# Deformable layer: a 25-shift dense part with far taps listed and gathered, instead of 49 shifts

### What does this kernel compute?

```python
xf = x.transpose(0, 2, 3, 1).reshape(N, P, C)          # x is group-normalised before
val = xf @ w_value + b_value
om = (xf @ w_off + b_off).reshape(N, P, G, OM)
offset = om[..., :2 * K].reshape(N, P, G, K, 2)
mask = om[..., 2 * K:3 * K]
sy = base_y[None, :, None, :] + offset[..., 1]
sx = base_x[None, :, None, :] + offset[..., 0]
...
for dy, dx, wgt in ((0, 0, (1 - ty) * (1 - tx)), (0, 1, (1 - ty) * tx), (1, 0, ty * (1 - tx)), (1, 1, ty * tx)):
    iy, ix = (y0i + dy, x0i + dx)
    acc = acc + gather(iy, ix) * (wgt * valid(iy, ix))[..., None]
out = (acc * mask[..., None]).sum(axis=3)
out = out.reshape(N, P, C) @ w_out + b_out
...                                                     # batch norm
return out * jax.nn.sigmoid(out)
```

### What was edited?

The dense part keeps 25 shifts (-2 to 2), which hold offsets up to one, in 9 groups of three or two shifts. The offsets and masks of a unit are computed four units ahead (those of units 1 to 3 in unit 0), kept in a DRAM tensor and loaded back for their unit by DMA. VectorE searches each row of a unit for the largest offsets (up to three are listed). Per image a chain of small steps numbers the listed taps (up to 128), gathers their offsets and masks and the four corners of the raw input by indirect DMA, computes their output, and TensorE adds it to the output sum of each unit with a one-hot matrix of positions. The flag for the wide pass now tells of a tap that did not fit in the lists, and is reduced two units before the end.

```diff
-REACH_NEAR = 2
+REACH_NEAR = 1
 NCL = 2 * REACH_NEAR + 1
 SPAN = REACH_NEAR + 1
+NSETS = 2 * SPAN + 1
 VW = WW + SPAN
 HROWS = HH // 2 + 2 * SPAN
+FAR = 3
+SLOTS = 4 * FAR
...
-    return 0 if s == -SPAN else 1 if s == -SPAN + 1 else 4 if s == SPAN else 3 if s == SPAN - 1 else 2
+    return s + SPAN
...
-        SIZES = [2, 3, 2, 2] * 5 + [2, 2]
+        SIZES = [3] * 7 + [2, 2]
         NGR = len(SIZES)
         G_FIRST = [sum(SIZES[:g]) for g in range(NGR + 1)]
...
         def prepared(U, t):
 
-            nxt = U + 1 < NU
-            if t in (3, 6, 42):
-                return [("o", U + 1, (1, 0, 2)[(3, 6, 42).index(t)])] * nxt
-            if t in (9, 12) and (t - 9) // 3 < len(pieces(U)):
-                return [("v",) + pieces(U)[(t - 9) // 3]]
-            return [("b", 1)] * (U == 0 and t == 45)
+            items = []
+            if U == 0 and t < 9:
+                items.append(("o", 1 + t // 3, KINDS[t % 3]))
+            if U == 0 and t == 8:
+                items.append(("b", 1))
+            if t in (9, 11, 13) and U + 4 < NU:
+                items.append(("o", U + 4, KINDS[(t - 9) // 2]))
+            v = (15, 18) if U == 0 else (5, 7)
+            if t in v and v.index(t) < len(pieces(U)):
+                items.append(("v",) + pieces(U)[v.index(t)])
+            b, u = divmod(U, 4)
+            if u == 3 and b + 1 < NB and t in (19, 23):
+                items.append(("c", b + 1, (19, 23).index(t)))
+            c = (12, 15, 22, 23, 24) if U == 0 else (-1, -1, 10, 12, 16)
+            if u == 0 and t in c:
+                items.append(("c", b, c.index(t)))
+            return items
 
         prep = [("b", 0), ("o", 0, 1), ("o", 0, 0)] + [("v",) + z for z in FIRST_PIECES] + [("o", 0, 2)]
         order = list(prep)
...
+            def spill_unit(U):
+                b, u = divmod(U, 4)
+                for kind in KINDS:
+                    sp.wait_ge(pp_used, 1 + USE["o", U, kind] + 1)
+                    if U == 0:
+                        sp.dma_start(parked[b][kind, :, :, u, :], halves((OX[:, :], OY[:, :], MK[:, 0, :])[kind])).then_inc(spilled_first, 16)
+                    else:
+                        k = staged(U, kind)
+                        sp.dma_start(parked[b][kind, :, :, u, :], halves(STG[:, k % 2, :])).then_inc(spilled[k % 2], 16)
+
+            def reload_unit(U):
+                b, u = divmod(U, 4)
+                for kind in KINDS:
+                    spills_done(sp, U, kind)
+                if U == 1:
+                    sp.wait_ge(spilled_first, 1 + 3 * 16)
+                sp.wait_ge(hy_ready, 1 + U * NCL)
+                sp.dma_start(halves(OY[:, :]), parked[b][1, :, :, u, :]).then_inc(oy_loaded, 16)
+                sp.wait_ge(hx_ready, 1 + U * NCL)
+                sp.dma_start(halves(OX[:, :]), parked[b][0, :, :, u, :]).then_inc(ox_loaded, 16)
+                if U >= 2:
+                    sp.wait_ge(hym, 1 + (U - 1) * NCL)
+                sp.dma_start(halves(MK[:, U % 2, :]), parked[b][2, :, :, u, :]).then_inc(mk_loaded[U % 2], 16)
+
+            spill_unit(0)
+            spill_unit(1)
+            reload_unit(1)
+            spill_unit(2)
+            spill_unit(3)
+            for U in range(NU):
+                if U + 4 < NU:
+                    spill_unit(U + 4)
+                if U + 2 < NU:
+                    reload_unit(U + 2)
...
             def mask_hat(U, cy):
-                pool.wait_ge(pp_used, 1 + USE["o", U, 2] + 1)
+                if U == 0:
+                    pool.wait_ge(pp_used, 1 + USE["o", U, 2] + 1)
+                else:
+                    pool.wait_ge(mk_loaded[U % 2], 1 + 16 * ((U + 1) // 2))
                 pool.wait_ge(hy_ready, 1 + U * NCL + cy + 1)
-                pool.tensor_tensor(HY[:, cy, :], HY[:, cy, :], MK[:, :], ALU.mult).then_inc(hym, 1)
+                pool.tensor_tensor(HY[:, cy, :], HY[:, cy, :], MK[:, U % 2, :], ALU.mult).then_inc(hym, 1)
...
+            def gather_offsets(b):
+
+                pool.wait_ge(rows_ready, 1 + b + 1)
+                for U in range(4 * b, 4 * b + 4):
+                    for kind in KINDS:
+                        spills_done(pool, U, kind)
+                for i in range(3):
+                    pool.indirect_dma_start(OE[:, i:i + 1], None, spill[b], bass.IndirectOffsetOnAxis(ap=RI[:, i:i + 1], axis=0)).then_inc(offsets_in, 16)
+
+            def gather_corners(b):
+
+                pool.wait_ge(corners_ready, 1 + b + 1)
+                for c in range(4):
+                    pool.indirect_dma_start(XC[:, c, :], None, d["x_tokens"], bass.IndirectOffsetOnAxis(ap=IX4[:, c:c + 1], axis=0)).then_inc(corners_in, 16)
+
             mask_hat(0, 0)
             for U in range(NU):
                 for cls in range(NCC):
-                    if U and cls == 9:
+                    if U and cls == 6:
                         add_out(U - 1)
+                    if U == 1 and cls == 1:
+                        gather_offsets(0)
+                    if U == 1 and cls == 3:
+                        gather_corners(0)
+                    if U and U % 4 == 0 and cls == 5:
+                        gather_offsets(U // 4)
+                    if U and U % 4 == 0 and cls == 7:
+                        gather_corners(U // 4)
+                    if U == NU - 2 and cls == 7:
+                        pool.wait_ge(far_max, 1 + 1)
+                        pool.partition_all_reduce(RMA[:, :], RM1[:, :], P, bass.bass_isa.ReduceOp.max).then_inc(flag_sem, 1)
                     cy, cx = divmod(cls, NCL)
...
+            ev = Chain(v, ev_step)
+
+            def find_far(U):
+
+                u = U % 4
+                v.wait_ge(pp_used, 1 + USE["o", U, 0] + 1)
+                ev(v.tensor_tensor(FM[:, :], FM[:, :], FX, ALU.max))
+                ev(v.max(BIG[:, u, :], FM[:, :]))
+                ev(v.max_index(WHERE[:, u, :], BIG[:, u, :], FM[:, :]))
+                v.tensor_copy(AT_F[:, u * FAR:u * FAR + FAR], WHERE[:, u, 0:FAR]).then_inc(ev_done, 1)
+
+            def rank_far(b):
+
+                ev(v.tensor_scalar(IS_FAR[:, :].rearrange("p (u j) -> p u j", j=FAR), BIG[:, :, 0:FAR], 1.0, None, ALU.is_gt))
+                v.wait_ge(ev_done, 1 + 4 * b + 4)
...
+            CHAIN_FIRST = {11: rank_far, 13: select_far, 16: locate, 18: corners, 21: gather_sum, 24: event_values}
+            CHAIN_BEFORE = {18: rank_far, 20: select_far}
+            CHAIN_WITHIN = {0: locate, 4: corners, 8: gather_sum, 14: event_values}
+
+            find_far(0)
             for U in range(NU):
+                b, u = divmod(U, 4)
                 for t in range(NSH):
                     product(U, t)
                     add(U, t)
-                    if U == 0 and t == 12:
+                    if U == 0 and t == 0:
                         group_scale(1, NB)
-            v.wait_ge(over, 1 + 2 * NU)
+                    if U == 0 and t in (2, 5, 8):
+                        find_far(1 + t // 3)
+                    if t == 17 and U + 4 < NU:
+                        find_far(U + 4)
+                    if U == 0 and t in CHAIN_FIRST:
+                        CHAIN_FIRST[t](0)
+                    if U and u == 0 and t in CHAIN_WITHIN:
+                        CHAIN_WITHIN[t](b)
+                    if u == 3 and b + 1 < NB and t in CHAIN_BEFORE:
+                        CHAIN_BEFORE[t](b + 1)
+                    if U == NU - 3 and t == 2:
+                        v.tensor_reduce(RM1[:, :], FLG[:, :, :].rearrange("p b c -> p (b c)"), AX.X, ALU.max).then_inc(far_max, 1)
+            v.wait_ge(flag_sem, 1 + 1)
             end = Chain(v, flag_step)
-            v.tensor_reduce(RM1[:, :], RA[:, :], AX.X, ALU.max).then_inc(over_done, 1)
-            v.wait_ge(flag_sem, 1 + 1)
             end(v.tensor_scalar(RM1[:, :], RMA[:, :], 0.0, None, ALU.is_gt))
             end(v.tensor_copy(far_flag, RM1[:, :]))
 
...
             def keep_offsets(U, kind):
+
                 z = ("o", U, kind)
-                a.wait_ge(pp_used, 1 + USE["b", min(U // 4, 1)] + 1)
-                if kind == 2 and U:
-                    a.wait_ge(hym, 1 + U * NCL)
+                b = U // 4
+                a.wait_ge(pp_used, 1 + USE["b", min(b, 1)] + 1)
+                src, bias = wp[:, PAIR[z] % 3, :, :].rearrange("p s n -> p (s n)"), BC[:, 2 + kind, b:b + 1]
+                if U == 0:
+                    dst = (OX[:, :], OY[:, :], MK[:, 0, :])[kind]
+                else:
+                    k = staged(U, kind)
+                    dst = STG[:, k % 2, :]
+                    if kind == 1:
+                        a.wait_ge(ev_done, 1 + U)
+                    if k >= 2:
+                        a.wait_ge(spilled[k % 2], 1 + 16 * (k // 2))
+                    if kind == 0 and U >= 5:
+                        a.wait_ge(proj, 1 + (U - 4) * NGR)
                 a.wait_ge(pp_ready, 1 + USE[z] + 1)
```

(160 more changed lines are left out.)

119 lines of the change are left out of this document (88 added, 31 removed).

### Where does the old version spend its time?

The page is one execution under the profiler, slowest core; times in us unless marked ns, Lnnn a source line. Parts: engine busy times, 40 slices in busy tenths (PEclk is TensorE's granted clock), DMA queues, the critical chain, the costliest instruction groups (busy, mean ns, idle before and its releaser), DMA issues. The chain is left out here.

```text
span 7789.4 us, 98217 instructions
## 1 busy us (share of the span) xinstructions
PE 6353.9 (82%) x36650; PEld 2224.0 (29%) x36650; DVE 6320.0 (81%) x12662; ACT 5460.1 (70%) x3944; POOL 2080.9 (27%) x1955
## 2 busy tenths in 40 slices
PE   8999999977887699897777777778777877777887
PEld 3333333323443244343221112222222222222223
DVE  7899898976764677578887778899888889888996
ACT  4233332214554555345999999999999999999996
POOL 6777777730001366465000000000000000001002
PEclk9999999978888799999999999999999999999998
DMA  1000000001000000000000000000000000000000
GB/s 53 1 1 1 1 1 1 1 7 29 24 25 10 9 1 1 3 1 7 1 1 1 1 1 1 1 1 1 12 1 1 1 1 1 12 1 1 1 1 22
DMA packets 19014, 45.65 MB, mean 6 GB/s; under 512 B 5736, under 2 KB 7530, under 8 KB 17515
## 3 DMA queue, kind: packets, MB, share of 16 engines
q1 hardware_dynamic: 18538, 39.33, 1.6%
HBM read 14.14 MB, written 8.39 MB: 3 GB/s over the span
## 5 line engine op out<-in xcount | busy, mean ns | idle before, releaser
L2508 ACT ACTIVATE aa_tanh<-aa_tanh 128x4096 f32<-128x4096 f32 (+5 forms) x1120 | 3671.2, 3367 | 24.0 <-DVE aa_tanh L2688 23.9
L2688 DVE TENSOR_SCALAR aa_tanh<-aa_f_times,aa_g_bias 128x1024 f32<-128x1024 f32 (+18 forms) x5120 | 2985.0, 645 | 473.8 <-PE aa_scores L2554 467.2
L2554 PE MATMUL aa_scores<-aa_tanh,aa_w_spread 128*32 128x512 f32 (+8 forms) x18432 | 2159.6, 582 | 815.4 <-ACT aa_tanh L2508 810.9
L2554 PEld LDWEIGHTS aa_scores<-aa_tanh,aa_w_spread 128*32 128x32 f32 x18432 | 578.8, 112 | 2244.8 <-ACT aa_tanh L2508 1126.3
L286 POOL TENSOR_TENSOR near_tap_weights<-near_hat_y_mask,near_hat_x 128x1024 f32<-128x1024 f32 x400 | 935.8, 2368 | 216.6 <-PE near_weights_spread L562 211.3
L576 PE MATMUL near_out_sum<-near_weighted,near_w_out 128*128 128x512 f32 x1408 | 710.6, 628 | 77.6 <-DVE near_weighted L366 76.6
L562 PE MATMUL near_weights_spread<-near_tap_weights,near_spread_consts 36*64 36x512 f32 x6272 | 763.1, 604 | 10.5 <-issue 6.0
L2476 POOL TENSOR_SCALAR aa_group_normed<-x_rows,norm_scale,aa_shift_plus 128x128 f32<-128x128 f32 x96 | 93.0, 981 | 2414.5 <-PE aa_turned L2595 1763.2
L2568 PE MATMUL aa_out_sum<-aa_weights,aa_normed 128*128 128x512 f32 (+3 forms) x1152 | 642.0, 641 | 59.7 <-DVE aa_weights L2697 56.9
L355 DVE TENSOR_TENSOR near_weights_spread<-near_weights_spread,near_values 128x1024 f32<-128x1024 f32 x432 | 529.2, 1225 | 67.4 <-PE near_weights_spread L562 61.5
L366 DVE TENSOR_TENSOR near_weighted<-near_weighted,near_weights_spread 128x1024 f32<-128x1024 f32 x432 | 527.3, 1221 | 20.8 <-DVE near_weights_spread L355 0.5
(11 more groups left out here) (360 smaller groups left out, 7170.9 us busy)
## 6 DMA issues: line engine op xcount, KB each, us to landing
l_taps<-l_scan_in_out SPq DMA_DIRECT2D x256, 64.0 KB, 2.0
x_rows<-in_x SPq DMA_DIRECT2D x4, 2048.0 KB, 12.7
out_x<-x_rows SPq DMA_DIRECT2D x3, 2048.0 KB, 6.3
out_x<-x_rows SPq DMA_DIRECT2D x8, 256.0 KB, 2.0
qa_weights_in<-in_quantum SPq DMA_DIRECT2D x1, 1280.0 KB, 5.7
near_spread_consts<-in_deform_consts SPq DMA_DIRECT2D x1, 805.5 KB, 7.6
l_weights<-in_mamba SPq DMA_DIRECT2D x1, 557.0 KB
consts_sb<-in_consts SPq DMA_DIRECT2D x1, 516.5 KB
```

The costliest lines, as they stand in the source:

```text
L2508: a.activation(TH[:, u % PLACES, 0:length], TH[:, u % PLACES, 0:length], ACT.Tanh).then_inc(th_ready, 1)
L2554: last = t.matmul(sp_[32 * q:32 * q + 32, n % 2, s:e], W2S[:, tt, :], TH[:, p, o + s:o + e], start=tt == 0, stop=tt == 3, tile_position=(0 ...
L2688: ins = v.tensor_scalar(TH[:, p, at[q]:at[q] + w - s], FR[:, m % 2, lo + s:CHUNK], GB[:, key:key + 1], None, ALU.add)
```

### How long did it take before?

| | |
|---|---|
| time, median of 3 (lowest to highest) | 7793.26 us (7793.01 to 7796.66) |
| span of the profiled execution | 7789.4 us |
| busy PE / DVE / ACT / POOL over the span | 82% / 81% / 70% / 27% |
| from 500 to 1000 us: PE / DVE / ACT / POOL busy | 475.91 / 448.96 / 160.50 / 357.64 us |
| granted TensorE clock, 500 to 1000 us | 1.00 of full speed |
| last addition of the deformable stage begins | 1660.47 us |

### What was expected?

VectorE and TensorE were taken to run level at about 100 us a unit; about 63 after saves 16 x 37 = 590 us, less 15 to 20 in unit 0, plus perhaps 6 at the end: 7210 us, range 7130 to 7290.

### Did it help?

Run time went down by 6.5%.

The changed kernel takes 7288.31 us (median of 4 runs, 7285.44 to 7290.34) beside 7793.14 us before: a ratio of 0.9355, 95% interval 0.9341 to 0.9369, so it is 505 us faster. The profiled execution took 7285.44 us, with a span of 7283.6 us. The last addition of the deformable stage begins at 1160.03 us; it was 1660.47 us before. So 500 us of the difference lie in this stage, as the prediction had it.

What follows compares the result with a forecast made beforehand.

Steps and rivals of the forecast that it cites:

- VectorE and TensorE level before, VectorE alone after: Dense deformable stage: VectorE 93 us and TensorE about 92 us a unit before; afterwards TensorE about 24 + 18 us, no longer level.
- the dense part with its turns: Each unit: nine shift groups 50 us, plus 4 to 5 us for offset, value and list turns among three PSUM pairs.
- The search at 4 us a unit: VectorE, each unit: three added passes over 1024 elements and a copy, estimated at 4 us a unit.
- The list at 16 us an image: Each image: some 45 small or medium operations and waits for gathers, about 16 us an image, 4 us a unit.
- 15 to 20 us lost in unit 0: Unit 0 does three extra units' offsets and image 0's whole list chain in line: 15 to 20 us lost.
- Waits for gathers: In each image's list chain: waits for gathers, counted within the list's about 16 us an image, no separate size.
- The end of the stage: Maximum over partitions leaves the end, where VectorE stood 11.65 us; last output addition remains, so perhaps 6 us won.

Runs made afterwards that it cites:

- parking: Changed kernel without search, list, gathers and list product; offsets still computed four units ahead, parked in DRAM and loaded back: 7078.43 us.

### Why was the prediction right in direction and 78 us short?

**Main cause.** The kernel is faster because the two engines that share the pace of the deformable stage have about half the work there: VectorE 41 operations of 1.22 us in a unit instead of 76, TensorE 25 spreads and 9 projections instead of 49 and 22. With only the dense part cut from 49 to 25 shifts the kernel took 7042 us, 751 us less than the 7793 us of before. VectorE's busy time fell by 648 us (6320.0 to 5671.8) and its waits for TensorE's spreads by 97 us (150.0 to 53.3); TensorE's busy time fell by 726 us (6353.9 to 5627.8). What either engine's cut alone would have given was not run. The changed kernel took 7288 us, so 246 us were given back: 143 by the list, 67 by the search, 36 by parking the offsets.

**VectorE and TensorE level before, VectorE alone after: the time came out, the second half did not.** The forecast put the dense part with its turns at about 55 us a unit, for 100 before, and TensorE at 42 us, no longer level. With the dense part alone a unit took 52.9 us. But over its last fifteen units, 793 us, TensorE was busy for 49.0 us a unit and VectorE for 48.7, so by busy time they were still level: the 42 us left out the matmuls for offsets and values, 7.3 us a unit in this run. It did little harm, as VectorE waited for spreads for only 42 of these 793 us.

**The search at 4 us a unit: right.** Taken out and put back, the search moved the time by 67 us, 4.2 us for each of 16 units: three passes of 1.22 us and a small copy. VectorE's busy time moved by 68.0 us.

**The list at 16 us an image, and 15 to 20 us lost in unit 0: the step that failed.** The forecast took some 45 operations of the list by their length plus a little waiting, and together with unit 0 that came to about 80 us. The runs gave 143 us for the list, 36 us an image, and of the 36 us for parking 21 lay in unit 0. So these terms measured 164 us, and that is where the missing 78 us are. It is luck that the miss is not larger: the dense part with its turns gained about 16 us more than forecast (751 us less the other 15 of parking, for 16 units x 45).

Of the list's 143 us, VectorE's busy time is 88 (5724.5 us with the search alone, 5812.3 in the changed kernel) and its waits for spreads are 40 (112.0 and 152.3). In one steady cycle of four units the changed kernel took 276.7 us and the kernel with the search but no list 242.4 us. Of the 34 us between them VectorE's busy time explains 23.9 (235.45 less 211.53 us); the other 10 are waits. The list has 48 VectorE operations an image in the trace, 7 of them (not 8) in the ranking. By their names, 9.5 of the 23.9 us are four tiny ones that lasted 1.3, 2.3, 2.3 and 4.4 us instead of 0.14 to 0.17. The remaining 14 us are near the forecast's 16. All four ended within 0.03 us of the end of a GpSimd product; the one of 4.4 us also reads what a gather wrote, so its cause is open. What the forecast had left out is that a VectorE operation on a few elements can last as long as a GpSimd product, and that VectorE then waits for spreads again.

**Waits for gathers: a small part of the list.** The forecast had them within its 16 us an image. With all 28 gathers and the waits for them left out, the kernel took 7267 us, 21 us less, 5 us an image; the list's VectorE operations put in by themselves, on zeros, cost 111 us.

**The end of the stage: right in kind.** The flag's wait of 11.65 us left the end; 3.7 us came of it where 6 were forecast, since VectorE's first operation of the next layer then waited 17.53 us for GpSimd, for 9.36 before.

**TensorE's clock: not in the forecast.** The granted clock was 1.00 in the steady stretch before and is 0.87 from 500 to 1000 us now. In the 38 us of a cycle with the list's beginning, in which TensorE was busy for 28, it was 0.69, in the 38 us before, with TensorE busy for 34, 1.00. From 300 to 900 us it was 0.98 with only the dense part, 0.97 with parking, 0.90 with the search, 0.86 with the list's VectorE operations and 0.88 in the changed kernel. What the clock by itself costs was not told apart: VectorE's waits for spreads were 112.0 us with the search and 106.0 us with the list's VectorE operations added, so the 111 us of that step are not found there.

### What carries over to other kernels?

When an engine that sets the pace loses half its work, price what is put in line on the same engine by a run with the new work alone, since here 178 of 751 us went back that way (67 for the search, 111 for the list's VectorE operations). Small operations are not priced by their number of elements: look at what another engine runs at that moment. Bookkeeping where GpSimd rests, or on an engine with slack, may cost less; no run here tried it. Work for an exception (here at most 128 taps an image) costs its full fixed chain, 36 us an image here: its VectorE operations alone cost 28 us an image when they worked on zeros.

### What did the runs show of the hardware that was not expected?

VectorE operations on 4 or 12 elements a partition lasted until a GpSimd product ended. Timeline of the kernel after (start us, duration, engine):

```profile
896.59 2.35 POOL L426 TENSOR_TENSOR near_tap_weights<-near_hat_y_mask,near_hat_x 128x1024 f32<-128x1024 f32 x1
...
897.71 1.26 DVE L521 TENSOR_SCALAR near_far_is<-near_far_top 128x12 f32<-128x12 f32 x1
898.89 2.35 POOL L378 TENSOR_TENSOR near_hat_y_mask<-near_hat_y_mask,near_mask 128x1024 f32<-128x1024 f32 x1
899.01 2.26 DVE L523 TENSOR_SCALAR near_far_missed<-near_far_top 128x4 f32<-128x4 f32 x1
901.19 2.35 POOL L426 TENSOR_TENSOR near_tap_weights<-near_hat_y_mask,near_hat_x 128x1024 f32<-128x1024 f32 x1
901.30 2.27 DVE L524 TENSOR_SCALAR near_far_half<-near_far_at 128x12 f32<-128x12 f32 x1
903.60 0.17 DVE L525 TENSOR_TENSOR near_far_at<-near_far_at,near_far_half 128x12 f32<-128x12 f32 x1
```

The three long ones end at 898.97, 901.27 and 903.57 us, each within 0.03 us of the end of a GpSimd product (898.94, 901.24 and 903.54). The next operation, with GpSimd idle, takes 0.17 us. In image 0, whose chain comes at another time, the same operation is short as well; all executions of line 524 in the kernel after (count, minimum, median and maximum in ns):

```profile
L524 DVE TENSOR_SCALAR near_far_half<-near_far_at x4: 173/2266/2268, 99.2 to 901.3; 128x12 f32<-128x12 f32 x4
```

GpSimd had no product between 78 and 112 us there. Not every small operation is held. In the run with the list's VectorE operations on zeros, two operations on one element a partition took 0.15 us in the middle of a product, while the next one, on two elements, lasted until its end:

```profile
120.85 2.36 POOL L373 TENSOR_TENSOR near_hat_y_mask<-near_hat_y_mask,near_mask 128x1024 f32<-128x1024 f32 x1
...
120.97 0.15 DVE L530 TENSOR_SCALAR near_event_yx_int<-near_event_pos_row_int 128x1 int32<-128x1 int32 x1
121.15 0.15 DVE L531 TENSOR_SCALAR near_event_yx_int<-near_event_pos_row_int 128x1 int32<-128x1 int32 x1
121.34 1.89 DVE L532 CAST near_event_base<-near_event_yx_int 128x2 f32<-128x2 int32 x1
```

The Trainium skill, page "SBUF — State Buffer", section "Who interferes with whom", says that GpSimd shares a pair of ports with VectorE, that a tensor_scalar in a two-port mode, or an operation with two inputs in SBUF, contends for it, and that the loser blocks for the whole instruction. The trace agrees: 2.27 us beside a product, 0.17 us without one. Which mode an operation ran in, the trace does not show.

The long operation of 4.4 us (sample points from base and offset, two inputs in SBUF), in the kernel after:

```profile
937.62 2.35 POOL L384 TENSOR_TENSOR x_rows<-x_rows,near_bn_out 128x1024 f32<-128x1024 f32 x1
937.90 4.40 DVE L557 TENSOR_TENSOR near_event_sample<-near_event_base,near_event_offset 128x2 f32<-128x2 f32 x1
...
939.92 2.35 POOL L426 TENSOR_TENSOR near_tap_weights<-near_hat_y_mask,near_hat_x 128x1024 f32<-128x1024 f32 x1
```

It ended 0.03 us after the second of two GpSimd instructions and fits too. But it also reads what a gather wrote, and took 0.15 us in the runs without gathers, so these two causes were not told apart.
